# Head mixing in two row tiles of 64, with a new order of steps, in an audio tower kernel

## The edit

Chunks become pairs of half chunks: 12 strips of 8 query rows without overlap (12 times 8 is 96, so the scored products run over 372 columns instead of 368), one strip on partitions 0 to 63 and one on 64 to 127. The mixing of a pair is two products of 64 rows and 64 moving columns on two row tiles of TensorE, into two PSUM banks. The scaling of the mixed maps becomes two vector operations instead of three. The still products ahead of the routing weights' transposes are gone, the order of some steps changes, and the assignment of steps to the three banks is now a list of its own. The order of round 0 is only written differently; in the last rounds a few first steps change place in the same manner as below.

```diff
+WY = W + NS - N
 IC = 16
 CHUNKS = 6
-STARTS = [0, 15, 30, 46, 61, 76]
 HALF = CHUNKS // 2
+IR = IC // 2
...
-STEPS = [
-    ("dots", 0), ("max", 0), ("av", 0), ("ev", 0), ("mix", 0), ("exa", 0), "Z5", "Z3", "Z2", ("sq", 0), ("exb", 0),
-    "Z6", ("inv", 0), "XE", ("dots", 1), ("rstd", 0), ("max", 1), ("scale", 0), "Z8", "Z0", "Z1", ("exa", 1), "XO",
-    ("mix", 1), ("exb", 1), ("av", 1), ("inv", 1), ("dots", 2), ("sq", 1), ("ev", 1), ("max", 2), "H0", "Z7", "OP",
-    ("rstd", 1), ("scale", 1), "shift", "H1", "TK", "TH2", "Z4", ("exa", 2), "TH", ("mix", 2), ("av", 2), "NH2",
-    "NH", ("exb", 2), ("dots", 3), "TX2", ("sq", 2), ("max", 3), "V2", ("exa", 3), ("inv", 2), "V3", "RT", "R2",
-    ("rstd", 2), "R3", ("scale", 2), "YF", "TX", "CT", ("ev", 2), ("mix", 3), "XS", "Y6", "Y5", "Y3",
-    ("sq", 3), "Y2", "hold", ("exb", 3), "Y1", ("inv", 3), ("av", 3), ("ev", 3), "Y4", ("rstd", 3), "Y7",
-    ("scale", 3), "Y0", "V0", "BS",
-]
+STEPS = [('dots', 0), ('max', 0), ('av', 0), ('ev', 0), ('mix', 0), ('exa', 0), 'Z5', 'Z3', 'Z2', ('sq', 0), ('exb', 0), 'Z6',
+ ('inv', 0), 'XE', ('dots', 1), ('rstd', 0), ('max', 1), ('scale', 0), 'Z8', 'Z0', 'Z1', ('exa', 1), ('mix', 1),
+ ('exb', 1), 'XO', ('inv', 1), ('av', 1), ('dots', 2), ('sq', 1), ('ev', 1), ('max', 2), 'H0', 'Z7', 'OP',
+ ('rstd', 1), ('scale', 1), 'shift', 'H1', 'TK', 'TH2', 'Z4', ('exa', 2), 'TH', ('av', 2), 'NH2', 'NH', ('exb', 2),
+ ('mix', 2), ('dots', 3), ('sq', 2), 'TX2', ('max', 3), 'V2', ('exa', 3), ('inv', 2), 'V3', 'RT', 'R2', ('rstd', 2),
+ 'R3', ('scale', 2), 'YF', 'TX', 'CT', ('ev', 2), ('mix', 3), 'XS', 'Y6', ('sq', 3), 'hold', ('exb', 3), 'Y5', 'Y3',
+ 'Y2', ('av', 3), 'Y1', ('ev', 3), ('inv', 3), 'Y4', ('rstd', 3), 'Y7', ('scale', 3), 'Y0', 'V0', 'BS']
...
-BANK = {step: n % NBANK for n, step in enumerate(FILLS)}
+BANKS = [['Z5', 'Z6', 'Z1', 'TK', 'TH', 'V3', 'TX', 'Y5', 'Y1', 'Y0'],
+ ['Z3', 'Z8', 'Z7', 'TH2', 'TX2', 'RT', 'CT', 'Y3', 'Y4', 'V0'],
+ ['Z2', 'Z0', 'OP', 'Z4', 'V2', 'YF', 'Y6', 'Y2', 'Y7', 'BS']]
+BANK = {step: n for n, steps in enumerate(BANKS) for step in steps}
...
-FILL_BUSY = {"CT": 2}
+FILL_BUSY = {}
...
-            whole = ps[:, 0:W]
+            whole = ps[:, 0:WY]
             return bass.AP(tensor=whole.tensor, offset=whole.offset,
-                           ap=[list(whole.ap[0]), [STARTS[HALF], 2 * SLOTS], [STARTS[1], HALF], [1, IC]])
+                           ap=[list(whole.ap[0]), [N, SLOTS], [IR, 2 * CHUNKS], [1, IR]])
...
                     for c in range(CHUNKS):
                         o = NS * (c % HALF)
-                        rows = yT[:, 2 * PLACE[s] + c // HALF, c % HALF, :, :].rearrange("p h i -> p (h i)")
                         for r in range(0, 128, DH):
-                            last = pe.matmul(ps_dots[r:r + DH, c // HALF, o:o + N], rows[:, r:r + DH],
+                            rows = yT[:, PLACE[s], 2 * c + r // DH, :, :].rearrange("p h i -> p (h i)")
+                            last = pe.matmul(ps_dots[r:r + DH, c // HALF, o:o + N], rows,
                                              xT[:, N * PLACE[s]:N * PLACE[s] + N], start=True, stop=True)
...
                     for c in range(CHUNKS):
-                        o = 128 * (c % HALF)
-                        last = pe.matmul(ps_mix[0:N, c // HALF, o:o + 128], probs[:, (s - 1) % 2, c, :],
-                                         mixk[:, :, :].rearrange("p g i -> p (g i)"), start=True, stop=True)
+                        for half in range(2):
+                            rows = slice(DH * half, DH * half + DH)
+                            last = pe.matmul(ps_mix[0:N, half, DH * c:DH * c + DH], probs[rows, (s - 1) % 2, c, :],
+                                             mixk[rows, :, :].rearrange("p g i -> p (g i)"), start=True, stop=True)
...
-                    products(ps[:, 0:W], [a[:, int(step[1]), :] for a in A], [m[:, 0:W] for m in xT_split])\
+                    products(ps[:, 0:WY], [a[:, int(step[1]), :] for a in A], [m[:, 0:WY] for m in xT_split])\
...
-                for a in range(2):
-                    dst = bass.AP(tensor=to.tensor, offset=to.offset + STARTS[HALF * a],
-                                  ap=[list(to.ap[0]), [row, HALF], [N, HEADS], [1, row]])
-                    dve.tensor_tensor(dst, mixed[:, a, :, :, 0:row],
-                                      scale[:, a, :, 0:row].unsqueeze(2).broadcast_to([N, HALF, HEADS, row]), ALU.mult)
-                dve.tensor_tensor(to[:, :, STARTS[HALF] - 1::STARTS[HALF]].rearrange("p g a -> p a g"),
-                                  mixed[:, :, HALF - 1, :, row],
-                                  scale[:, :, HALF - 1, row].unsqueeze(2).broadcast_to([N, 2, HEADS]), ALU.mult)\
-                   .then_inc(aT_ready, 1)
+                to = aT[:, (s - 1) % 2, :].rearrange("p (g c r i) -> p r c g i", g=HEADS, c=CHUNKS, r=2)
+                mixed = ps_mix[0:N, :, 0:DH * CHUNKS].rearrange("p r (c g i) -> p r c g i", c=CHUNKS, g=HEADS)
+                scale = arstd[:, :, :].rearrange("p (r c) i -> p r c i", r=2)
+                for half in range(2):
+                    last = dve.tensor_tensor(to[:, half, :, :, :], mixed[:, half, :, :, :],
+                                             scale[:, half, :, :].unsqueeze(2).broadcast_to([N, CHUNKS, HEADS, IR]),
+                                             ALU.mult)
+                last.then_inc(aT_ready, 1)
```

More of the change, by code:

```diff
@@ L44, in table_columns @@
 def table_columns():
-    widths = [("ident", 128), ("vecT", 12), ("gate", E), ("ln_g", HEADS), ("ln_b", HEADS // 2), ("diag16", IC),
+    widths = [("ident", 128), ("vecT", 12), ("gate", E), ("ln_g", HEADS), ("ln_b", HEADS // 2), ("diag16", IR),
               ("mixw", HEADS), ("b2", 128), ("rev", TILES * E)]
@@ L129, in present @@
     return exists(G + LAG[step], NG)
-ORDER_0 = [
-    ("dots", 0), ("max", 0), ("exa", 0), "prepF", ("exb", 0), ("inv", 0), "XE", "XO", "shift", "V3", ("dots", 1), ("max", 1),
-    ("mix", 1), ("exa", 1), ("sq", 1), ("exb", 1), "TK", ("rstd", 1), ("inv", 1), ("dots", 2), ("max", 2),
[3 rows of a table removed]
[L139 to L144, removed]
[3 rows of a table removed]
[L148 to L155, removed]
+ORDER_0 = [('dots', 0), ('max', 0), ('exa', 0), 'prepF', ('exb', 0), ('inv', 0), 'XE', 'XO', 'shift', 'V3', ('dots', 1),
+ ('max', 1), ('mix', 1), ('exa', 1), ('sq', 1), ('exb', 1), 'TK', ('rstd', 1), ('inv', 1), ('dots', 2), ('max', 2),
+ ('exa', 2), ('scale', 1), 'V2', 'TH', 'NH', ('exb', 2), ('mix', 2), ('sq', 2), ('av', 2), ('dots', 3), ('inv', 2),
+ ('ev', 2), 'TX', ('rstd', 2), ('max', 3), ('scale', 2), 'Y6', 'Y3', 'Y0', ('exa', 3), 'Y7', ('mix', 3), 'XS', 'Y4',
+ ('av', 3), ('sq', 3), ('exb', 3), ('ev', 3), 'Y5', 'Y2', 'V0', ('rstd', 3), 'Y1', ('inv', 3), ('scale', 3), 'prepG',
+ 'BS']
+ORDERS_END = [[('dots', 0), ('mix', 0), ('max', 0), 'Z5', ('sq', 0), 'Z8', ('exa', 0), ('av', 0), 'Z1', ('exb', 0), 'Z2',
+  ('inv', 0), ('ev', 0), ('dots', 1), ('rstd', 0), ('scale', 0), 'Z3', 'Z0', ('av', 1), ('max', 1), ('mix', 1),
+  ('ev', 1), ('exa', 1), ('sq', 1), ('exb', 1), 'Z6', 'Z7', ('inv', 1), 'H0', 'OP', ('dots', 2), ('max', 2),
+  ('rstd', 1), ('scale', 1), ('exa', 2), 'TH2', 'Z4', ('exb', 2), 'NH2', ('av', 2), 'H1', ('mix', 2), ('dots', 3),
+  ('max', 3), ('ev', 2), ('sq', 2), 'TX2', ('inv', 2), ('exa', 3), 'V3', 'RT', ('exb', 3), 'R2', ('rstd', 2), 'R3',
+  ('scale', 2), 'YF', 'shift', 'CT', ('mix', 3), ('sq', 3), 'V2', ('inv', 3), ('rstd', 3), ('av', 3), 'hold',
[4 rows of a table added]
 def order(G):
@@ L270, in audio_tower @@
         mixc = sb("mixc", [128, HEADS])
-        mixk = sb("mixk", [128, HEADS, IC])
+        mixk = sb("mixk", [128, HEADS, IR])
         tokT = split("tokT", [128, KT, 128])
@@ L304, in audio_tower @@
         bias_old = sb("bias_old", [128, SLOTS])
-        yT = sb("yT", [128, 2 * SLOTS, HALF, HEADS, IC])
+        yT = sb("yT", [128, SLOTS, 2 * CHUNKS, HEADS, IR])
         v_sb = sb("v_sb", [N, SLOTS, HEADS * DH])
@@ L313, in audio_tower @@
         probs = sb("probs", [128, 2, CHUNKS, N])
[L314 to L320, removed]
+        sq = sb("sq", [N, 2 * CHUNKS, HEADS, IR])
+        sum4 = sb("sum4", [N, 2 * CHUNKS, 4, IR])
+        sum2 = sb("sum2", [N, 2 * CHUNKS, 2, IR])
+        sumsq = sb("sumsq", [N, 2 * CHUNKS, IR])
+        lnvar = sb("lnvar", [N, 2 * CHUNKS, IR])
+        arstd = sb("arstd", [N, 2 * CHUNKS, IR])
+        aT = sb("aT", [N, 2, HEADS * NS])
         oT = split("oT", [128, HEADS // 2, SLOTS, N])
@@ L654, in attention @@
                         last = pe.matmul(ps_av[o:o + DH, NS * (g // 2):NS * (g // 2) + N],
-                                         v_sb[:, (s - 2) % SLOTS, DH * g:DH * g + DH], aT[:, s % 2, N * g:N * g + N],
+                                         v_sb[:, (s - 2) % SLOTS, DH * g:DH * g + DH], aT[:, s % 2, NS * g:NS * g + N],
                                          start=True, stop=True)
@@ L815, in square @@
```

(10 more changed lines are left out.)

## The computation

```python
h = patches(x) @ W.T + b                        # 64 x 92 x 128
q, k, v = split_heads(layernorm(h) @ w_qkv.T)   # 8 heads of 64
attn = softmax(q @ k.T * scale)                 # 8 x 92 x 92 for each sequence
a = einsum('bhij,hg->bgij', attn, reattn_w)     # mixing of the heads
a = (a - mean_g(a)) * rsqrt(var_g(a) + eps) * ln_g + ln_b
h = h + (a @ v) @ w_out.T + b_out
h = h + moe(layernorm(h))                       # routed experts + shared expert
```

## The kernel as it stood

| | |
|---|---|
| time, median of 3 runs | 656.58 us (654.03 to 658.36) |
| profiled execution: time, span | 655.03 us, 653.2 us |
| TensorE busy (matmul / weight load) | 617.7 us (95%) / 546.2 us (84%) |
| VectorE, ScalarE, GpSimd busy | 456.6, 406.8, 368.0 us |
| the 40 us from 340: TensorE, VectorE, ScalarE, GpSimd busy | 39.48, 30.52, 27.68, 24.60 us |
| mixing products (line 646), busy | 100.2 us in 768 instructions |
| dots (line 635), busy | 75.0 us in 1536 instructions |
| still products ahead of the routing transposes (line 705) | 9.0 us in 30 instructions |
| mean granted TensorE clock | 0.987 of full speed |

### Its profile

How to read it: one execution, slowest core, us unless ns; L and a number is a source line. 1 busy time by engine, 2 the same in 40 slices (tenths; PEclk the granted TensorE clock), 3 DMA queues, 4 the chain that set the end, 5 groups by cost and what they waited for, 6 DMA issues and landing times.

```text
span 653.2 us, 15605 instructions
## 1 busy us (share of the span) xinstructions
PE 617.7 (95%) x5537; PEld 546.2 (84%) x5537; DVE 456.6 (70%) x1386; ACT 406.8 (62%) x1346; POOL 368.0 (56%) x545
## 2 busy tenths in 40 slices
PE   8886889999999999999999999999999999999896
PEld 7775789898889889898889889898989989887674
DVE  5443767868677777868777786868777786867553
ACT  3476566766857667675866667675866667666400
POOL 2556438565665748565674757565673856546300
PEclk9898989999999999999999999999999999999999
DMA  6000020210303030120303020020302020020303
GB/s 226 1 25 25 1 95 26 79 52 13 118 2 106 25 106 25 46 86 10 101 21 107 25 102 28 29 103 1 107 24 106 26 69 38 14 94 1 106 1 116
DMA packets 15453, 37.34 MB, mean 57 GB/s; under 512 B 1808, under 2 KB 4240, under 8 KB 15376
## 3 DMA queue, kind: packets, MB, share of 16 engines
q1 hardware_dynamic: 15376, 36.35, 16.4%
HBM read 33.14 MB, written 3.20 MB: 56 GB/s over the span
## 4 chain that ended last, share of the span: by engine, by line
PE 74%; ACT 8%; DVE 6%; POOL 5%; issue 4%; DMA 2%; SPq 0%; POOLq 0%; ACTq 0%; DVEq 0%
PE ps_mix L646 14%; PE ps_fill L419 11%; PE ps_fill L421 9%; PE ps_fill L420 9%; PE ps_dots L635 8%; PE ps_av L654 7%; PE ps_fill L782 6%; PE ps_fill L575 4%; ACT sq L815 3%; POOL sum L1236 2%; DVE aT L1093 2%; PE ps_fill L774 2%; POOL sum L1239 1%; ACT v_sb L905 1%; ACT v_sb L904 1%
## 5 line engine op out<-in xcount | busy, mean ns | idle before, releaser
L1236 POOL TENSOR_TENSOR sum<-sq 92x384 f32<-92x384 f32 x64 | 64.4, 1006 | 117.6 <-ACT sq L815 117.6
L807 ACT ACTIVATE ex<-ps_dots,negmax 128x92 f32<-128x92 f32 x384 | 123.7, 340 | 6.5 <-DVE negmax L1074 6.1
L646 PE MATMUL ps_mix<-mixk,probs 128*92 128x128 f32 x768 | 100.2, 282 | 6.1 <-DVE aT L1095 6.1
L646 PEld LDWEIGHTS ps_mix<-mixk,probs 128*92 128x92 f32 x768 | 89.4, 165 | 13.0 <-issue 8.0
L1176 DVE SCALAR_TENSOR_TENSOR act<-ps_fill,b_neg,spread 128x368 f32<-128x368 f32 x123 | 67.9, 591 | 21.5 <-PE ps_fill L421 16.1
L1230 POOL TENSOR_TENSOR probs<-ex,rinv 128x552 f32<-128x552 f32 x64 | 70.9, 1108 | 18.4 <-DVE rinv L1080 18.4
L807 ACT ACTIVATION_READ_ACCUMULATOR ex<-ps_dots,negmax 128x1 f32 x384 | 80.6, 210 | 0.0
L635 PE MATMUL ps_dots<-xT,yT 128*64 128x92 f32 x1536 | 75.0, 248 | 5.2 <-ACT ex L807 4.6
L635 PEld LDWEIGHTS ps_dots<-xT,yT 128*64 128x64 f32 x1536 | 65.4, 139 | 10.2 <-ACT ex L807 8.7
L1093 DVE TENSOR_TENSOR aT<-ps_mix,arstd 92x360 f32<-92x360 f32 x128 | 61.8, 523 | 6.3 <-ACT arstd L825 4.2
L1074 DVE TENSOR_REDUCE negmax<-ps_dots 128x6 f32<-128x552 f32 x64 | 46.6, 728 | 20.2 <-PE ps_dots L635 20.1
(11 more groups left out here) (193 smaller groups left out, 1550.8 us busy)
## 6 DMA issues: line engine op xcount, KB each, us to landing
spread<-weights SPq DMA_DIRECT2D x64, 368.0 KB, 5.4
xin<-in_x SPq DMA_DIRECT2D x16, 372.0 KB, 3.1
out<-fT SPq DMA_DIRECT2D x16, 184.0 KB, 1.9
act<-w_raw SPq DMA_DIRECT2D x1, 576.0 KB, 6.8
w_sb<-w_raw SPq DMA_DIRECT2D x1, 576.0 KB, 7.4
qkv<-qk_raw SPq DMA_DIRECT2D x1, 512.0 KB, 5.4
spread<-tok_raw SPq DMA_DIRECT2D x1, 256.0 KB, 3.6
spread<-wv_raw SPq DMA_DIRECT2D x1, 256.0 KB, 5.9
```

The source lines that it names most:

```text
L646: last = pe.matmul(ps_mix[0:N, c // HALF, o:o + 128], probs[:, (s - 1) % 2, c, :], mixk[:, :, :].rearrange("p g i -> p (g i)"), start=True ...
L807: last = act.activation(ex[:, s % 2, c, :], ps_dots[:, c // HALF, o:o + N], ACT.Exp, bias=negmax[:, c:c + 1], accum_out=sums[:, s % 2, c:c ...
L1236: pool.tensor_tensor(sum4[:, :, :, :], sq[:, :, 0:4, :], sq[:, :, 4:8, :], ALU.add)\
```

## Expected

The prediction took TensorE as the bound and summed -23 (mixing) + 17 (tiling changes) - 5 (still products) + 1 - 1 (small terms) = -11 us, so 646 us, with 632 to 661 for 8 in 10.

## Measured

The edit saved 2.8% of the run time.

The changed kernel takes 638.12 us (636.88 to 639.33), a ratio of 0.972 to the kernel before (95% interval 0.967 to 0.976): 18.7 us less than 656.8 us, the mean of the four runs of the kernel before that this ratio stands on, inside the forecast range and beyond its middle of 646 us. The profiled execution has a span of 637.5 us, 15.7 us under that of before; ten steady rounds, from one start of the experts' sum to another, went from 37.15 to 36.00 us each.

The account below looks back on a forecast made before the run.

Parts of the forecast that it names:

- TensorE is the bound: Where the change acts, TensorE is busy 39.48 of 40 us from 340; other engines have 9 us or more to spare.
- Two row tiles run side by side, and the weight load of 92 columns sets 79 ns a pair: Mixing: a block of twelve pairs takes 0.95 us instead of 1.31; 0.36 us times 64 gains 23 us.
- Six more changes of tiling a round, about 0.17 us each: TensorE's order: 16 tiling changes a round instead of 10, over 16 rounds, cost about 17 us.
- The still products are 5 us on the chain, and the routing weights are ready without them: Ahead of the routing weights' transposes: removing two still products saves 0.34 us 15 times, 5 us, if the weights are ready.
- The new order is worth nothing beyond the changes of tiling counted: Order of steps: priced at nothing beyond the tiling changes already counted.
- Four more columns in each scored product (1 us lost) and one vector operation fewer (1 us won): Small terms: wider scored products lose 1 us; one vector operation fewer before each value product wins about 1 us.
- The way to slower, loads that don't run side by side: Mixing: 24 loads of 79 ns make 1.9 us a block, ending near 706 us; slower by over 1% given 0.13.

## Review

### Why the prediction was right, and where it fell short

The kernel went from 656.8 to 638.12 us. The cause of these 2.8% has three parts, each shown by taking it alone. The mixing in two row tiles, the largest: with it back on the whole array and all else as changed, the kernel took 648.66 us, 12 us more. The still products: put back alone, about 6 us more (642.66 us). The new order: with the old list of steps in the changed kernel it took 643.78 us, 7 us more, and one of its moves alone, made in the kernel before, gained 5.6 us. With that 5.6 us the parts add up to 23.6 us, more than the 18.7 measured. By count they depend on one another: between value products and scores, where the new order puts the third mixing, a mixing on the whole array pays two more changes of tiling a round than in the old order, which at 0.17 us makes about 5 us. This was counted, and not measured.

- *TensorE is the bound.* Right. It is busy for 358.3 of 360.0 us in ten steady rounds after the change and 366.3 of 371.5 before, and all three gains are TensorE time or TensorE waiting.

- *Two row tiles run side by side, and the weight load of 92 columns sets 79 ns a pair.* Right, with a pace a little off. The chain after the change shows 1.12 us a block, as 0.95 us for the pairs and 0.17 for one change of tiling make it; in the trace the pairs start 82 ns apart, and 0.14 us are left for the change. With the products of a block ordered tile by tile a block took 1.83 us and the kernel 686.47 us; with half the weight columns and the same moving columns the block took 0.80 us, and its pairs started 56 ns apart. The Trainium skill, page TensorEngine Tiling (Array Packing), section Tiling Modes, says that different tiles can execute weight loads and products in parallel; the trace agrees, with 82 ns for a pair in two tiles and 82 ns for one instruction where neighbours share a tile. The Trainium skill, page TensorE: Matmul & The Clock Gate, in its section on LDWEIGHTS, puts the load at the number of columns over 1.2, in ns, by which 92 columns make an estimate of 77 ns; the measured 82 ns stand 5 ns above it.

- *Six more changes of tiling a round, about 0.17 us each.* Right in size. A block of mixing goes in for about 0.14 us, and the whole-array product behind it takes 0.37 instead of 0.17 us. The Trainium skill, page TensorEngine Tiling (Array Packing), section Tiling Modes, says that a change of mode drains TensorE; the trace agrees in that time is lost at both ends, by these two figures. Putting the mixing back on the whole array loses the gain of four blocks, 0.36 us each, and saves four changes of 0.17 us, which makes 0.76 us a round; it lengthened a round by 0.74 us.

- *The still products are 5 us on the chain, and the routing weights are ready without them.* Right: a round took 0.29 us more when they were put back, and the changed kernel does not wait for the routing weights in its steady rounds.

- *The new order is worth nothing beyond the changes of tiling counted.* This step failed: the new order was put at nothing without a reason, and so the forecast gain of 11 us came out too small. The squaring of 0.80 us stood on ScalarE between two copies for which TensorE waited, 0.31 us ahead of the experts' sum in 13 rounds, while ScalarE had been idle for 2.2 us just before. Moved into that gap, alone and in the kernel before, it gained 5.6 us (ratio 0.991, interval 0.989 to 0.993), and with the old order in the changed kernel the wait came back. The sum with this term is about -17 us, and -18.7 were measured (the ratio's interval is 16 to 21 us). The wait stood in the trace of before, 4.1 us in 13 rounds, and in the diff a step moved across the copy behind it; the two were not put together.

- *Four more columns in each scored product (1 us lost) and one vector operation fewer (1 us won).* Neither was tried alone, so what they cost or gave stays open. The scored products with 372 columns show a mean of 337 ns instead of 330.

- *The way to slower, loads that don't run side by side.* Not what happened. It was priced at 706 us, 50 us above the kernel before; the kernel whose neighbours share a tile is close to that case and came 31 us above it. It has the gain of the new order, which the price left out, and four of each twelve instructions of a tile still ran beside the other tile.

### What to carry to other kernels

When products with half the rows and half the moving columns are put on two row tiles, alternate the tiles (a block took 1.12 us so, and 1.83 us in the order tile by tile), and price the pair by its weight columns: 92 of them made 82 ns a pair, 46 made 56. The moving columns need a look as well, since the scores, with only 64 weight columns but 92 moving ones, go at 79 ns a pair. Count the changes of tiling in the order of instructions before the gain is believed; by count, six more at 0.17 us here took back about 1.0 of 1.44 us a round. And when a list of steps is reordered on a bound engine, look for that engine's short repeated waits, then at what stands on the other engine's queue just ahead of the releaser: 0.3 us thirteen times was worth as much as the still products.

### What was not expected of the hardware

Running side by side was free. Instructions of 64 rows, 92 weight columns and 64 moving columns started 82 ns apart where neighbours shared a tile, and pairs in two tiles started 82 ns apart as well. Even with the products of a block ordered tile by tile, the lower tile's first four instructions ran beside the upper tile's last four, so that the block took 1.83 us and not the 2.1 that 24 instructions at 82 ns and a change of tiling make. With 46 weight columns the pairs started 56 ns apart. What sets that pace was not tried; the scores' 79 ns for 92 moving columns, scaled to 64, make 55 ns (an estimate), so the moving columns may be what does.
